# Four graph layers on one core: node phases written out block by block, combine and preparation in one pipeline, the second map of layer 2 folded

**Profiler page.** One profiled execution on the slowest core, in us unless ns is written; L12 is line 12 of the kernel. 1 busy time (PEld: TensorE's weight loads), 2 busy tenths in 40 slices (PEclk: granted clock), 3 DMA queues, 4 the chain that ended last, 5 costly groups with the idle time before them and its releaser, 6 DMA issues.

```text
span 6478.0 us, 112742 instructions
## 1 busy us (share of the span) xinstructions
PE 4260.7 (66%) x23030; PEld 3732.6 (58%) x23030; DVE 3539.7 (55%) x10709; ACT 3450.2 (53%) x14711; POOL 4248.9 (66%) x4511
## 2 busy tenths in 40 slices
PE   0000012149999998899999974544544898888886
PEld 0000001149988887788888873444443677777775
DVE  8899300058777775466666653232322346666665
ACT  0000000036666663488888856666666257777774
POOL 2346777767777773377777746777776237777772
PEclk9999999999999998799999995555555879999998
DMA  8321333334444444133333342333324123333333
GB/s 310 105 41 48 75 74 81 75 67 93 93 93 92 92 93 33 42 79 78 80 78 79 78 39 75 79 79 78 79 78 70 9 55 78 79 78 79 79 77 36
DMA packets 660008, 506.41 MB, mean 78 GB/s; under 512 B 445238, under 2 KB 563269, under 8 KB 659830
## 3 DMA queue, kind: packets, MB, share of 16 engines
q0 software_dynamic: 195888, 316.94, 22.4%
q1 hardware_dynamic: 381718, 148.41, 9.6%
q10 hardware_dynamic: 82352, 40.52, 2.2%
HBM read 423.69 MB, written 96.48 MB: 80 GB/s over the span
## 4 chain that ended last, share of the span: by engine, by line
POOL 26%; PE 16%; issue 16%; DMA 14%; DVE 5%; DVEq 1%; POOLq 1%; ACT 1%; SPq 0%; ACTq 0%
POOL gath L695 25%; DMA gath<-table,rows 11%; PE bank L1395 3%; PE bank L1372 2%; DVE work L1160 2%; PE bank L1397 2%; DMA rows<-rows_a 2%; PE bank L1391 2%; PE bank L1439 2%; PE bank L1458 1%; DVE acc L1144 1%; PE bank L1463 1%; DMA rows<-rows_b 1%; DVE work L1156 1%; PE bank L1348 1%
## 5 line engine op out<-in xcount | busy, mean ns | idle before, releaser
L695 POOL DMA_INDIRECT gath<-table,rows x3520 | 3342.6, 950 | 1341.6 <-issue 969.0
L839 ACT ACTIVATE sel<-acc,rows 128x32 f32<-128x32 f32 x10560 | 2294.7, 307 | 702.7 <-DVE acc L1135 701.3
L1144 DVE TENSOR_TENSOR acc<-acc,bank 128x160 f32 (+1 forms) x3520 | 1206.5, 343 | 1081.9 <-PE bank L1391 710.3
L1395 PE MATMUL bank<-work,sel 128*128 128x160 f32 (+1 forms) x5280 | 1343.2, 336 | 91.3 <-DVE acc L1144 90.1
L1372 PE MATMUL bank<-w,work 128*128 128x224 f32 (+2 forms) x5280 | 1167.5, 344 | 112.5 <-DVE work L1160 102.2
L1397 PE MATMUL bank<-work,sel 128*128 128x160 f32 x5280 | 1157.6, 301 | 0.0
L630 POOL DMA_INDIRECT rows_a<-acc x782 | 768.6, 983 | 529.8 <-ACT acc L776 292.3
L1372 PEld LDWEIGHTS bank<-w,work 128*128 128x128 f32 (+1 forms) x5280 | 893.0, 192 | 260.4 <-DVE work L1160 194.6
L1395 PEld LDWEIGHTS bank<-work,sel 128*128 128x128 f32 x5280 | 886.1, 191 | 189.7 <-DVE acc L1144 162.7
L1156 DVE TENSOR_TENSOR work<-bank,gath 128x256 f32<-128x256 f32 x1320 | 555.4, 421 | 765.7 <-DMA gath<-table,rows 721.3
L1391 PE MATMUL bank<-gath,sel 128*128 128x160 f32 x1760 | 549.0, 493 | 602.7 <-DMA gath<-table,rows 588.0
(11 more groups left out here) (199 smaller groups left out, 3370.8 us busy)
## 6 DMA issues: line engine op xcount, KB each, us to landing
gath<-table,rows POOLq DMA_INDIRECT x3520
rows<-rows_b SPq DMA_DIRECT2D x330, 128.0 KB
rows_a<-acc ACTq DMA_DIRECT2D x1, 30360.0 KB, 111.5
rows<-rows_a SPq DMA_DIRECT2D x110, 256.0 KB
acc<-in_rows_a SPq DMA_DIRECT2D x34, 793.5 KB
acc<-in_rows_b SPq DMA_DIRECT2D x34, 368.0 KB, 3.6
rows_given<-acc SPq DMA_DIRECT2D x34, 368.0 KB, 3.9
rows_a<-acc POOLq DMA_INDIRECT x782
```

The costliest lines, as they stand in the source:

```text
L695: pool.indirect_dma_start(gath[q][:, u, :], None, table_dram[n][:, :], bass.IndirectOffsetOnAxis(ap=flat[:, u * w + first:u * w + first + ...
L839: i = act.activation(sel[q][:, t, at:at + BIN], hot, ACT.Copy, scale=e[:, k:k + 1])
L1144: dve.tensor_tensor(sums, sums, bank(6 + b, P, 256 * h, 256 * h + L.width), ALU.add).then_inc(S["fl"].sem, 1)
L1395: pe.matmul(out, sel[qv][:, t, 96:224], work[:, a + NF:a + NF + L.width], start=True, stop=False, skip_group_check=True)
```

**Starting point.**

| | us |
|---|---|
| median of three runs (6477.2 to 6480.1) | 6478.95 |
| the profiled execution | 6479.6 |
| its span | 6478.0 |
| PE busy | 4260.7 (66%) |
| POOL busy | 4248.9 (66%) |
| DVE busy | 3539.7 (55%) |
| ACT busy | 3450.2 (53%) |
| mean granted TensorE clock | 0.886 |

**Reference program.**

```python
h = max(layernorm(x), 0)
x = x + L0(h, ...)     # sums by src; (sums @ W_out)/32 + skip; silu, and a sigmoid gate on the vectors
h = max(layernorm(x), 0)
x = x + L1(h, ...)     # h@W_si + 0.5*(sums @ W_l2) with node and edge factors
h = max(layernorm(x), 0)
x = x + L2(h, ...)     # h + relu( (sums @ W1..W5) @ Ws|Wv ): two linear maps after the sum
h = max(layernorm(x), 0)
x = x + L3(h, ...)     # cos(angle)*(h@W_sc) + sin(angle)*(sums @ W2), angle = 0.1 * sums @ W3
```

**Modification.**

- The node phases after layers 0 to 3 are no loops any more: `NodeSteps` lists steps, and every engine's code is written out for each step. In step s TensorE turns block s straight from `acc` (no `stg`, no staging copies), multiplies block s-1, and prepares blocks whose norm is known. The preparation of the next layer runs in the same steps, a few blocks behind.
- The norm comes in batches: one block each before layers 2 and 3, and 7, 7, 6, 3 and 2 blocks before layer 1, where ScalarE also needs a sigmoid per block. `bn_aggr` takes the place of L923 to L928.
- Layer 0's products cover 896 columns in place of 1,088; in the preparation h is turned in two transposes to one bank (6), one ScalarE copy, and two products with strided columns to one bank (7) take the place of four.
- Ws and Wv are folded into layer 2's `wsum` at the head of layer 2's edge phase (transposes, copies, products with `w2s`, `w2v`), so that one product with plain rows is left, and its relu and update.
- `acc` is cleared in five parts as the blocks are turned. The table lies in `work`, so ScalarE waits for `td` before layers 1 and 3.
- SP: four of the five table stores come first, then (before layer 1) the node row and the late loads, then the first two row loads, then the last table store. The output is stored in five parts, and layer 3's angles and last operations run in five parts between blocks.

```diff
+NORM_BATCHES = {0: (7, 7, 6, 3, 2), 1: (1,) * BLOCKS, 2: (1,) * BLOCKS}
...
+        for a, b in self.batches:
+            step = b + 2
+            for j in range(a, b):
+                while len(self.normed.get(step, ())) == 2:
+                    step += 1
+                self.normed.setdefault(step, []).append(j)
...
     (sync)
-            wait(sp, s_c[0]["stg"], BLOCKS)
-            wait(sp, s_c[0]["stga"], BLOCKS)
+            tables(1, range(STORES - 1))
+            wait(sp, s_c[0]["trn"], BLOCKS)
             sp.dma_start(first_node, first_node_dram...).then_inc(s_nodes_of, 16)
             sp.wait_ge(s_lz, 1)
             for dst, src in late:
                 sp.dma_start(dst, src).then_inc(s_lw, 16)
             for n in range(1, 4):
-                tables(n)
+                if n > 1:
+                    tables(n, range(STORES - 1))
                 edge_rows(n)
...
-                pipeline(sp, GROUPS, 2, 0, 0, body)
+                for g in range(2):
+                    body(g, 0, g)
+                if n:
+                    tables(n, range(STORES - 1, STORES))
+                pairs(sp, 2, GROUPS, body)
...
     (scalar)
+                for s in range(steps[n].count):
+                    if s < BLOCKS:
+                        turn_sums(s)
...
+                    if s in steps[n].root:
+                        root(steps[n].root[s])
+                    if n in (0, 2):
+                        for j in steps[n].blocks(s, 2):
+                            tabled(j)
+                        for j in steps[n].blocks(s, 1):
+                            turn_h(j)
+                    for j in steps[n].blocks(s, 0):
+                        normed(j)
+                    if n == 0 and 0 <= s - 1 < BLOCKS:
+                        gated(s - 1)
...
     (vector, head of layer 2's edges)
+                if n == 2:
+                    dve.wait_ge(s_lw, 16 * len(late))
+                    for m, f in sum_factors(2):
+                        ins = dve.tensor_scalar(m, m, f, None, ALU.mult)
+                    ins.then_inc(s_lf, 1)
+                    for i in range(4):
+                        dve.wait_ge(s_fold, i + 1)
+                        ins = dve.tensor_copy(turned_w[0:96, 2 * i:2 * i + 2, :, :], ...)
...
     (vector, node phase)
+                    if s < BLOCKS:
+                        turn_sums(s)
+                    if 0 <= s - 1 < BLOCKS:
+                        update(s - 1)
+                    if n < 3:
+                        for j in steps[n].blocks(s, 0 if n == 1 else 2):
+                            aside(j)
+                        if s in steps[n].root:
+                            scales(steps[n].root[s])
+                        if 0 <= s - 1 < BLOCKS:
+                            if n == 0:
+                                gated(s - 1)
+                            normal(s - 1)
...
     (tensor)
+                def turn_sums(j, L=L, C=C):
+                    wait(pe, C["ca"], j - 1)
+                    wait(pe, C["cd"], j - 1)
+                    for c, (a, b) in enumerate(L.chunks):
+                        for i in range(4):
+                            at = (4 * j + i) * L.width
+                            ins = pe.transpose(bank(2 * (j % 2) + c, b - a, 128 * i, 128 * i + 128), acc[:, at + a:at + b], ident[:, :])
...
+                def turn_h(j, T=T):
+                    wait(pe, T["h"], j + 1)
+                    wait(pe, T["hts"], j)
...
+                def prepare(j, n=n, T=T):
+                    wait(pe, T["hts"], j + 1)
+                    wait(pe, T["tab"], j)
+                    wait(pe, T["side"], j)
...
+                for s in range(steps[n].count):
+                    if s < BLOCKS:
+                        turn_sums(s)
+                    if 0 <= s - 1 < BLOCKS:
+                        products(s - 1)
+                    if n in (0, 2):
+                        for j in steps[n].blocks(s, 2):
+                            prepare(j)
+                        for j in steps[n].blocks(s, 1):
+                            turn_h(j)
```

More of the change, by code:

```diff
@@ L461, in _, with tables @@
                 sp.dma_start(attr[:, :], t["node_vec1"].rearrange("(j p) c -> p (j c)", p=P)).then_inc(s_nodes, 16)
-            def tables(n):
+            def tables(n, parts):
                 S, m = s_p[n], BLOCKS // STORES
-                for i in range(STORES):
+                for i in parts:
                     wait(sp, S["h"] if n == 2 else S["tab"], m * (i + 1))
@@ new lines, in root, with normed @@
+                def root(i, n=n, T=T):
+                    a, b = steps[n].batches[i]
+                    wait(act, T["mean"], b)
+                    act.activation(small[:, RSTD, a:b], moments[:, a:b, 1], ACT.Sqrt, bias=small[:, 9, 0:1]).then_inc(T["root"].sem, 1)
+                def normed(j, n=n, T=T):
+                    wait(act, T["rstd"], 1 + next(i for i, (a, b) in enumerate(steps[n].batches) if a <= j < b))
+                    if n != 1:
+                        wait(act, T["ht"], j - 1)
+                    h = table[:, j * NF:(j + 1) * NF] if n == 1 else hbuf[j % 2]
+                    act.activation(h, xj(j), ACT.Relu, bias=small[:, NMR, j:j + 1],
+                                   scale=small[:, RSTD, j:j + 1]).then_inc(T["h"].sem, 1)
@@ new lines, in normal, with scales @@
+                def normal(j, C=C, T=T):
+                    wait(dve, C["ev"], j + 1)
+                    dve.bn_stats(stats[:, j, :], xj(j)).then_inc(T["bn"].sem, 1)
+                    wait(dve, T["bn"], j + 1)
+                    dve.bn_aggr(moments[:, j, :], stats[:, j, :]).then_inc(T["mean"].sem, 1)
+                def scales(i, n=n, T=T):
+                    a, b = steps[n].batches[i]
+                    wait(dve, T["root"], i + 1)
+                    link(dve.reciprocal(small[:, RSTD, a:b], small[:, RSTD, a:b]))
+                    dve.scalar_tensor_tensor(out=small[:, NMR, a:b], in0=moments[:, a:b, 0], scalar=-1.0,
+                                             in1=small[:, RSTD, a:b], op0=ALU.mult, op1=ALU.mult).then_inc(T["rstd"].sem, 1)
@@ new lines, in products @@
+                def products(j, n=n, C=C, order=order):
+                    wait(pe, C["ca"], j + 1)
+                    wait(pe, C["cd"], j + 1)
+                    wait(pe, C["t1"] if n == 0 else C["ev"], j - 1)
+                    for i, (c, k, rr, lo, hi) in enumerate(order):
+                        ins = pe.matmul(bank(4 + j % 2, P, lo, hi), sumT[j % 2][0:rr, c, 128 * k:128 * k + 128],
+                                        wsum[n][0:rr, c, k, lo:hi], start=(i == 0), stop=(i == len(order) - 1), skip_group_check=True)
+                    ins.then_inc(C["big"].sem, 1)
```

496 lines of the change are left out of this document (245 added, 251 removed).

**Forecast.** Edges run at GpSimd's pace, unchanged; node phases are bound by TensorE (layers 0, 2) or chains through several engines (layers 1, 3). Terms -26.4, -6.6, -96.9 and -11.3 sum to -141.2, from 6478.95 to 6338 us, range 6290 to 6410.

**Effect.** Change in run time: -2.7%.

The changed kernel takes 6319.24 us (median of ten runs, 6311.94 to 6331.08) where the kernel before, timed beside it, takes 6479.52: a ratio of 0.9732, with a 95% interval of 0.9699 to 0.9765. The profiled execution of the changed kernel took 6322.39 us for a span of 6320.4, so 157.6 us of span went. The forecast of 6338 lay 19 us above the median and inside its range; its terms did not come out so evenly.

What follows compares the result with a forecast made beforehand.

Steps and rivals of the forecast that it cites:

- 113.8: Layer 0 to 1: time in us at which the 25th block's products end, low clock at the start included.
- 123.8: Layer 0 to 1: time in us at which SP issues the fourth table store, after block 19's copy.
- 4.1 for a fifth: Layer 3: net cost in us of each turned fifth, 5.5 us of VectorE work with 1.3 hidden; four counted.
- little interleaving: Rival: pipelines fail to interleave, layers 0 and 2 keep today's lengths but for folded products; 6430 us, chance 0.08.
- Double steps: Layer 0: steps preparing two blocks take 7.0 us, with waits of about 1.2 and 0.9 at single banks 7 and 6.
- Block 19's copy: Layer 0's tail: this table copy comes 9.7 us after the last products, and the fourth table store waits for it.
- Loads: Layer 0 to 1: SP's 40 late weight loads, 21.9 us, stand ahead of the last table store; without them 138.7, not 150.3.
- The body of a step: Layer 0: TensorE's step that prepares nothing, 3.2 us, with products at a floor of about 0.28 us.
- The case of 2.45 us: Layer 1: lower alternative to VectorE's forecast 2.7 us a block, giving -13 us instead of -6.6.
- Cheaper late loads or double steps: Rival: SP's loads run early enough or the two waits overlap, layer 0 gains 12 to 22 more; 6320 us, chance 0.17.
- Code late: Rival: straight-line code is fetched late, some 21 more packets for TensorE costing 57 us; about 6395 us, chance 0.12.
- Low clock throughout: Rival: TensorE's mixed pipeline is granted clock 0.50 throughout the node phases; about 6590 us, slower, chance 0.05.

Runs made afterwards that it cites:

- late loads: Changed kernel with SP issuing the 40 late loads four at a time behind row loads of layer 1's groups 2 to 11; 6314.04 us, ratio 0.9715.
- spread fifths: Changed kernel with the four operations that turn a fifth of layer 3's output in four successive steps, not one; 6312.85 us, ratio 0.9715.
- apart: Changed kernel with layer 2's preparation waiting until all 25 blocks are combined, fold and direct sums kept; 6362.40 us.
- plain gate: Changed kernel with layer 0's gate a plain copy instead of a sigmoid, one table load in place of ten; 6321.37 us.
- one a step: Changed kernel with at most one block prepared in a step of layer 0's pipeline, not two; 6305.87 us, ratio 0.9706.

**Why the prediction was right, and where it was not.**

Its total was near in part by luck: three phases came out 7 to 14 us shorter than forecast, 29 in all, one phase 6 longer and the rest of the span 6 longer, and these partly cancel. The gains of three phases lie outside the bounds that the forecast gave for each (20.2 us in layer 1 against at most 13, 105.4 in layer 2 against at most 103, 5.0 in layer 3 against at least 6). Some of its sums are a little off their terms: 113.8 should be 113.5, 123.8 should be 123.5, 4.1 for a fifth 4.2, and the rival of little interleaving comes to 6424, not 6430; none of this changes the reading.

**Layer 0 to 1 (150.3 forecast, 143.2).** Right in its mechanism. Double steps: 7.0 forecast, 6.43, with the waits that were named (1.0 and 0.6). Block 19's copy: 9.7 us behind the last products, measured 9.6. Loads: 21.9, measured 21.5, on the path. Two terms were off. The body of a step was 3.2 and measures 2.83, because a product at the floor takes 0.24 rather than 0.28 (eight in 1.96): -9.3 over 25 steps. The first blocks were to run at the low clock, +4.6; but the first 11 us are at 1.00. In its place three stretches inside the phase fell to the lower level, at 2561.6, 2594.8 and 2625.6, each behind a double step with its waits of 1.0 and 0.6 us (other such steps kept the clock up), and cost about as much: 1.3, 1.7 and 1.6 us by these steps' transposes and products against the same rows at full clock. That the two amounts agree is luck. Up to the last products the clock is 0.95; in the tail behind them it is 0.50, as in the preparation before.

ScalarE's ten loads hid but for what the final chain holds, as costed. There the sigmoid ended at 2634.54, the load ran to 2635.84 and the root started at 2635.94: 1.4 us. The Trainium skill (ScalarE: Activation LUTs, What ACT_TABLE_LOAD costs) gives 2.66 us for a switch; the load's own 1.28 agrees, the rest doesn't show in this chain, and the measurement decides. So the 1.4 us that the Trainium skill would have added were not there.

**Layer 1 to 2 (79.1, 65.5).** The bound was right, the step's price was not: 2.7 us a block, measured 2.34, which is 9 us. It was put together from lengths where a start-to-start time is what counts: the aggregation 0.2 (0.09 to the next start), the scaling 0.18 (0.08), the reciprocal 0.25 (0.18). Another 3 us were set aside for a low clock at the start that didn't come in this trace (0.96 over the phase). It came in three of the other ten (late loads, spread fifths, apart), where the phase took 66.8 to 67.0 us rather than 65.5, so it costs some 1.4. The case of 2.45 us, priced at -13, was the nearer end, and the measured -20.2 lies beyond it.

**Layer 2 to 3 (111.8, 103.3).** The mechanism held, with "apart" behind the pipeline's share. The eight products and eight transposes, forecast at 3.1, take 2.80: -7.5 over 25 blocks. The low clock at the start cost 4.4 (first sets 3.65 in place of 1.9) rather than 6; over the first 12 us the clock was 0.62 here and 0.60 in "late loads" (103.5 us for the phase), but 0.80 to 0.88 in the eight other traces with this pipeline (100.3 to 101.1). The end, from block 24's products to the gather, took 12.9 rather than 10.3, as the last preparations lose their cover and wait 0.6 to 0.8 each for VectorE. The fold was costed at nothing, and the run without it doesn't speak against that. Layer 2's first gathers came as the forecast said, without a break: the first 40 start at most 1.30 us apart.

**Layer 3 to the end (77.2, 83.5).** A step that failed. The blocks are shorter than 2.0 (1.77: -5.8) and the stall is what was forecast, 4.04 against 4.1. But the term took TensorE to go on at full speed behind it. Behind each stall of 3.33 the rows run at the lower level (1.2 GHz) for some microseconds; five blocks are on average 7.1 us longer than without a turned fifth (6.2, 7.3 and 7.8), not 4.1, four times 3 or 12 us. The spread kernel, with gaps of 1.04 or below and a clock of 1.00 over three such periods, shows this term. By the Trainium skill (TensorE: Matmul & The Clock Gate, What's actually happening) the engine's clock is halved after idle time and comes back with activity; the trace agrees with that, and here it makes 7.1 us out of gaps of 4.0. The forecast weighed the low clock only for whole phases, not behind a stall.

**Elsewhere.** Nothing was costed, and it came to +6.4. The loops are the same; over the eleven traces layer 1's edges took 1131.9 to 1136.3 us, layer 2's 1128.1 to 1132.6, layer 3's 1131.3 to 1135.4, the start up to the first cut 2524 to 2533. Before, layer 3's edges took 1129.7, below all of them. So part of it may be more than scatter. One row points to GpSimd: in layers 1 to 3 a gather lasts 946 ns on average before and 947 to 951 in the eleven traces, which over the 880 gathers of a layer is 1 to 4 us. Why they last longer, and so the cause, stays open.

**The rivals.** *Cheaper late loads or double steps* priced 6320 and the time came out at 6319, but not for that reason: both cost about what the forecast said, and the savings came from other terms. *Code late*: the two instruction queues carry 71 packets against 50 before (16 and 34), 21 more, which is the number that the forecast had reckoned for TensorE alone; TensorE's gaps with no releaser stay under 0.4 us in layer 0 and go with the table loads ("plain gate"); the one of 3.33 in layer 3 goes when VectorE's work is spread, so it was not code. That also agrees with the Trainium skill (Runtime: NRT & Kernel Launch, Instruction fetch mechanics), by which sequential fetch is mostly hidden.

```profile
q8 instruction: 29, 0.48, 0.0%
q14 instruction: 42, 0.34, 0.0%
```

*Low clock throughout*: the phases ran at 0.84, 0.96, 0.91 and 0.81; the preparation, alone at 0.50, runs at full clock between products. *Little interleaving*: "apart" shows what that would have been, in layer 2 alone 39 us.

**What to carry to other kernels.**

Price a stall of TensorE at its length plus the time that it then runs at the lower clock: here gaps of 4.0 us cost 7.1, and the same work on VectorE in pieces of 1 us left the clock up. The length of one gap doesn't settle it: gaps of 1.0 and 0.6 us inside one double step of layer 0 were followed by the lower clock at three places. Add up a chain on VectorE by start-to-start times, not by lengths, where one operation doesn't read what the one ahead of it wrote. When an order of work gets shorter, look at what each queue had hidden under its old length: SP's 40 loads cost nothing before, 11.5 us after, and nothing again among the next layer's row loads.

**What the runs showed of the hardware that was not expected.**

26 table loads of 1.28 us in a phase of 109 us cost no more than 18 that these runs can tell, since ScalarE had the time. A small operation on VectorE with nothing to wait for starts 0.08 us behind the start of one that lasts 0.16. TensorE entered layer 0's phase at full clock in all eleven traces, out of edges at 0.99 to 1.00, and layer 2's at half in all of them, out of edges at 0.50. The phases of layers 1 and 3, with edges at 0.99 to 1.00 as well, began at half in some traces and at full clock in others (layer 3's first sixteen transposes lasted 3.65 us in the changed kernel and 1.95 in "one a step"). So the clock of the edges alone doesn't tell that of the start, and the forecast had taken layer 2's start for layers 0 and 1.
